# Attention in a six-stage kernel: two heads for each maxima unit, three score banks, one exponential for each bank

**Trace summary.** One profiled execution on the slowest core, in us unless ns is written; L12 is line 12 of the kernel. 1 busy time (PEld: TensorE's weight loads), 2 busy tenths in 40 slices (PEclk: granted clock), 3 DMA queues, 4 the chain that ended last, 5 costly groups with the idle time before them and its releaser, 6 DMA issues. The chain is left out here.

```text
span 2469.9 us, 30940 instructions
## 1 busy us (share of the span) xinstructions
PE 2148.0 (87%) x10481; PEld 1558.9 (63%) x10482; DVE 1371.0 (56%) x2208; ACT 739.0 (30%) x1156; POOL 461.5 (19%) x394
## 2 busy tenths in 40 slices
PE   2899999899996999999998777776399898999894
PEld 1344444344334788888885555554299898899893
DVE  6766766666744232232325999998444344444441
ACT  1044544444464121211113211111233233333330
POOL 5010111001000000000003777771102202220211
PEclk7578988887997999999999999998699999999997
DMA  7513532342301101010002233333324424442433
GB/s 192 110 55 48 103 75 58 74 89 54 51 3 51 52 0 51 0 51 0 0 0 62 70 83 81 82 71 142 136 91 120 105 68 121 121 131 77 120 74 90
DMA packets 77511, 182.91 MB, mean 74 GB/s; under 512 B 9480, under 2 KB 15848, under 8 KB 77320
## 3 DMA queue, kind: packets, MB, share of 16 engines
q1 hardware_dynamic: 68424, 160.20, 24.4%
q0 software_dynamic: 8960, 20.98, 4.5%
HBM read 143.39 MB, written 41.94 MB: 75 GB/s over the span
## 5 line engine op out<-in xcount | busy, mean ns | idle before, releaser
L483 DVE TENSOR_REDUCE a_maxima<-a_ring 128x1 f32<-128x512 f32 x512 | 342.0, 687 | 132.4 <-PE a_ring L636 131.8
L397 ACT ACTIVATE a_weights<-a_score_ps 128x1024 f32<-128x1024 f32 x256 | 253.1, 1022 | 366.8 <-PE a_score_ps L660 366.8
L1403 PE MATMUL c_y<-c_kv_hi,c_toeplitz 128*128 128x512 f32 x576 | 212.2, 452 | 70.8 <-DVE c_kv_lo L1290 70.0
L1021 DVE TENSOR_TENSOR f_inter<-f_silu,f_gu_ps 128x512 f32<-128x512 f32 x64 | 44.0, 687 | 321.6 <-ACT f_silu L940 321.6
L1938 PE MATMUL e_unit<-e_x_hi,e_gu_hi 128*128 (+1 forms) x1024 | 179.1, 298 | 30.4 <-issue 30.4
L1873 DVE TENSOR_TENSOR e_inter<-e_silu,e_unit 128x256 f32<-128x256 f32 (+1 forms) x128 | 57.0, 446 | 254.4 <-PE e_unit L1938 201.1
L1403 PEld LDWEIGHTS c_y<-c_kv_hi,c_toeplitz 128*128 128x128 f32 x576 | 117.1, 208 | 123.5 <-issue 87.8
L1938 PEld LDWEIGHTS e_unit<-e_x_hi,e_gu_hi 128*128 128x128 f32 x1024 | 158.2, 195 | 41.4 <-issue 32.8
L636 PE MATMUL a_ring<-a_stack0k,a_stack0q 62*128 62x512 f32 x256 | 144.0, 583 | 42.2 <-DMA a_stack0k<-mask_rows 24.4
L1938 PE MATMUL e_unit<-e_x_lo,e_gu_hi 128*128 (+1 forms) x1024 | 178.2, 297 | 1.0 <-issue 1.0
L1938 PE MATMUL e_unit<-e_x_hi,e_gu_lo 128*128 (+1 forms) x1024 | 178.4, 297 | 0.0
(11 more groups left out here) (245 smaller groups left out, 4019.3 us busy)
## 6 DMA issues: line engine op xcount, KB each, us to landing
r_raw<-in_experts SPq DMA_DIRECT2D x64, 768.0 KB, 4.3
c_toeplitz<-k_split SPq DMA_DIRECT2D x32, 512.0 KB, 5.0
f_raw<-in_ffn SPq DMA_DIRECT2D x16, 768.0 KB, 6.4
qk_hi<-a_qk_hi SPq DMA_DIRECT2D x8, 1024.0 KB, 4.4
qk_lo<-a_qk_lo SPq DMA_DIRECT2D x8, 1024.0 KB, 7.4
c_x_rows<-in_ctx_rows SPq DMA_DIRECT2D x32, 256.0 KB, 2.6
a_ctx_raw<-in_ctx SPq DMA_DIRECT2D x8, 512.0 KB, 8.3
a_stack0q<-qk_hi SPq DMA_DIRECT2D x32, 128.0 KB
```

Of the source, the lines that this page charges most:

```text
L397: act.activation(weights[:, s % 2, 2 * u:2 * u + 2, :], score_ps[:, u, :, :], ACT.Exp, scale=SCALE).then_inc(exp_done, 1)
L483: dve.tensor_reduce(maxima[:, h * TC + tc:h * TC + tc + 1], ring[:, place % 2, :], AX.X, ALU.max).then_inc(taken, 1)
L1021: dve.tensor_tensor(inter[:, par, :], silu[:, par, :], gu_ps[:, bank(g, t, m), 1, :], ALU.mult).then_inc(mult_done, 1)
L1403: mm = pe.matmul(y_ps[:, par, lc, :], toeplitz[:, slot, part, cols], products[:, par, mc, :], start=(mc == k == 0), stop=(mc == lc and k = ...
```

**Old kernel.**

| what | value |
|---|---|
| median of the runs | 2457.24 us |
| profiled execution: its span | 2469.9 us |
| TensorE busy | 2148.0 us (87%) |
| VectorE busy | 1371.0 us (56%) |
| ScalarE busy | 739.0 us (30%) |
| 300 to 400 us: TensorE, VectorE, ScalarE busy; granted clock | 91.58, 69.90, 44.39 us; 0.87 |
| 400 to 500 us: the same | 90.98, 63.97, 40.04 us; 0.81 |
| 700 to 750 us: the same | 48.13, 12.50, 36.48 us; 1.00 |

**Computes.**

```python
q = einsum('oc,bct->bot', Wq, target) + bq      # target = layernorm(x); k and v from source = ctx
q, k, v = (r.reshape(b, 16, 16, 512) for r in (q, k, v))
dot = einsum('bhdt,bhds->bhts', q, k) / sqrt(16)
mask = target_mask[:, :, :, None] * source_mask[:, :, None, :]
dot = mask * dot - (1.0 - mask) * 1e6
amap = softmax(dot, axis=-1) * mask
x = x + einsum('bhts,bhds->bhdt', amap, v).reshape(b, 256, 512)
```

**Change tried.** The attention is written out for all batches instead of in loops with registers. A ring unit has two banks and there are two units (before: two single banks). A maxima unit holds two heads of one block of 128 queries, whose matmuls use rows 0 to 49 and 64 to 113, and one reduction reads both banks. The scores have three banks, and each has an exponential of its own; the weighted sums have one bank instead of two. The rows for the maxima follow the mask rows directly, so that nothing has to be zeroed. ScalarE does the normalising and the mask rows, which VectorE did; the splits take a whole tile in one instruction; the weights are loaded from ScalarE's queue; the bias of the values is masked ahead on GpSimd. The unread matmul stays, in front of the first score pair of a step.

```diff
-ROWS_MAX = ROWS_HEAD - 2
+ROWS_MAX = ROWS_MASK
+ROWS_ALL = ROWS_MAX + 2
+LEAD = HEADS
...
-        ring = ctx.enter_context(nc.psum_tensor("a_ring", [P, 2, T], F32))
-        score_ps = ctx.enter_context(nc.psum_tensor("a_score_ps", [P, 2, 2, T], F32))
-        pv_ps = ctx.enter_context(nc.psum_tensor("a_pv_ps", [P, 2, T], F32))
+        UNITS, BANKS = 2, 3
+        ring = ctx.enter_context(nc.psum_tensor("a_ring", [P, UNITS, 2, T], F32))
+        score_ps = ctx.enter_context(nc.psum_tensor("a_score_ps", [P, BANKS, T], F32))
+        pv_ps = ctx.enter_context(nc.psum_tensor("a_pv_ps", [P, T], F32))
...
+        SCORE_STEPS = B * HEADS
+        STEPS = range(-LEAD, SCORE_STEPS + 6)
+        PAIRS_BATCH = 2 * HEADS
+        SPLIT_AT, QK_AT, QK_FIRST, V_AT, OUT_AT = 3, (6, 7), (1, 2), 0, 4
...
+            def split_tgt(b):
+                act.wait_ge(shift_done, 1 if b == 0 else 2)
+                if b:
+                    act.wait_ge(tgt_lo_done, b)
+                for cc in range(CC):
+                    t = CC * b + cc
+                    act.activation(normed[:, cc, :], residual[:, t, :], ACT.Identity, bias=shift[:, t:t + 1], scale=rstd[:, t:t + 1]).then_inc(norm_done, 1)
+                act.wait_ge(norm_done, CC * (b + 1))
+                act.activation(tgt_hi[:, :, :], normed[:, :, :], ACT.Copy).then_inc(tgt_hi_done, 1)
...
+            def exps(step, u):
+                if u == 0 and step >= 2:
+                    act.wait_ge(pv_done, step - 1)
+                pair = 2 * step + u
+                act.wait_ge(score_full, pair + 1)
+                for half in range(2):
+                    act.activation(weights[:, step % 2, 2 * u + half, :], score_ps[:, (2 * pair + half) % BANKS, :], ACT.Exp,
+                                   scale=SCALE).then_inc(exp_done, 1)
+
+            def take_weighted(quad):
+
+                act.wait_ge(pv_done, 4 * quad + 4)
+                if quad >= 2:
+                    act.wait_ge(taken, place["quads", (quad - 2) // 4, (quad - 2) % 4 // 2] + 1)
+                act.activation(pv_sb[:, quad % 2, :], pv_ps[:, :], ACT.Copy).then_inc(pv_evac, 1)
...
+            for step in STEPS:
+                b, h = divmod(step, HEADS)
+                if has_scores(step):
+                    exps(step, 0)
+                if h % 4 == 1 and 0 <= step - 5 < SCORE_STEPS:
+                    take_weighted((step - 5) // 4)
+                if has_scores(step):
+                    exps(step, 1)
...
+            def take_max(m, i):
+                h, tc = m % HEADS, 2 * (m % 2) + i
+                pair = slice(h // 2 * 2, h // 2 * 2 + 2)
+                dve.wait_ge(full, place["max", m, i] + 1)
+                dve.tensor_reduce(maxima[:, pair, tc], ring[:, slot_of(("max", m, i)), :, :], AX.X, ALU.max).then_inc(taken, 1)
...
+            def maxima_scores(m, i):
+
+                b, h = divmod(m, HEADS)
+                q, k = stack[b % 2]
+                tc = 2 * (m % 2) + i
+                if h % 8 == 0 and i == 0:
+                    pe.wait_ge(stacked[h // 8], 256 * (b + 1))
+                unit_free(("max", m, i))
+                for half in range(2):
+                    rows = slice(ROWS_HEAD * half, ROWS_HEAD * half + ROWS_MAX)
+                    mm = pe.matmul(ring[:, slot_of(("max", m, i)), half, :], q[rows, h // 2, tc * P:(tc + 1) * P], k[rows, h // 2, :], start=True, stop=True)
+                mm.then_inc(full, 1)
...
+            def scores(step, u):
+
+                b, h = divmod(step, HEADS)
+                q, k = stack[b % 2]
+                sc, tile, pair = h % TC, h // TC * 2 + u, 2 * step + u
+                if h % 8 == 0 and u == 0:
+                    pe.wait_ge(nmax_placed[h // 8], 32 * (b + 1))
+                if pair:
+                    pe.wait_ge(exp_done, 2 * pair - 1)
+                if u == 0:
+                    pe.matmul(score_ps[:, 2 * pair % BANKS, :], w_hi[:, 0, 0, 0:P], w_hi[:, 0:2, :, :].rearrange("p n c o -> p (n c o)")[:, 0:T],
+                              start=True, stop=True)
+                for half in range(2):
+                    rows = slice(ROWS_HEAD * half, ROWS_HEAD * half + ROWS_ALL)
+                    mm = pe.matmul(score_ps[:, (2 * pair + half) % BANKS, :], k[rows, tile, sc * P:(sc + 1) * P], q[rows, tile, :], start=True, stop=True)
+                mm.then_inc(score_full, 1)
...
+            for step in STEPS:
+                if step == 0:
+                    pe.wait_ge(ones_placed, 4 * 16)
+                for i in range(2):
+                    if has_maxima(step):
+                        maxima_scores(step + LEAD, i)
+                    if has_scores(step):
+                        scores(step, i)
+                if has_scores(step - 1):
+                    weighted(step - 1)
```

More of the change, by code:

```diff
@@ L164, in attention @@
[L164 to L217, removed]
+        SCORE_STEPS = B * HEADS
+        STEPS = range(-LEAD, SCORE_STEPS + 6)
+        PAIRS_BATCH = 2 * HEADS
+        SPLIT_AT, QK_AT, QK_FIRST, V_AT, OUT_AT = 3, (6, 7), (1, 2), 0, 4
+        def has_maxima(step):
+            return step + LEAD < SCORE_STEPS
@@ new lines, in has_scores, with extra_of @@
+        def has_scores(step):
+            return 0 <= step < SCORE_STEPS
+        def extra_of(step):
+            b, h = divmod(step, HEADS)
+            if h == V_AT and 0 <= b < B - 1:
+                return "v", b + 1
+            at = QK_AT if b >= 0 else QK_FIRST
+            if h in at and b + 2 < B:
+                return "qk", b + 2, at.index(h)
+            if h == OUT_AT and 0 < b:
+                return "out", b - 1
+            if h == 2 and 0 < b:
+                return "quads", b - 1, 1
+            if h == 10 and 0 <= b < B:
+                return "quads", b, 0
+            for g in range(2):
+                done = divmod(step + LEAD - 8 * (g + 1), HEADS)
+                if done[1] == 1 and 0 <= done[0] < B:
+                    return "turn", done[0], g
+            return None
@@ L323, in _ @@
-            batch(Pass(0, 0))
-            batch(Pass(1, 1))
-            with sp.Fori(1, (B - 4) // 2) as i:
-                batch(Pass(2 * i, 0))
-                batch(Pass(2 * i + 1, 1))
-            for b in range(B - 4, B - 1):
-                batch(Pass(b, b % 2))
+                stack_heads(0, g)
+            for par in range(2):
+                for half in range(2):
+                    src = dram["mask_rows"][0, 4:6, :].unsqueeze(1).broadcast_to([2, TILE_ST, T])
+                    row = ROWS_HEAD * half + ROWS_MAX
+                    sp.dma_start(stack[par][1][row:row + 2, :, :].bitcast(F32), src).then_inc(ones_placed, 16)
@@ L331, in _ @@
+            store_qk(1)
+            stack_heads(1, 0)
+            place_maxima(0, 0)
+            stack_heads(1, 1)
+            place_maxima(0, 1)
+            for b in range(1, B):
+                if b + 1 < B:
+                    store_qk(b + 1)
+                    stack_heads(b + 1, 0)
+                place_maxima(b, 0)
+                if b + 1 < B:
+                    stack_heads(b + 1, 1)
+                place_maxima(b, 1)
         @block.gpsimd
@@ new lines, in _ @@
+            for n in range(2):
+                split_qk(0, n)
+            deviations(range(CC, TILES))
+            split_src(1)
+            split_tgt(1)
+            for step in STEPS:
[6 more added lines that the diff above has]
+                    exps(step, 1)
+                if h == SPLIT_AT and 0 <= b and b + 2 < B:
+                    split_src(b + 2)
+                    split_tgt(b + 2)
+                if h == (QK_AT if b >= 0 else QK_FIRST)[1] + 1 and b + 2 < B:
+                    for n in range(2):
+                        split_qk(b + 2, n)
@@ new lines, in take_qk @@
+            def take_qk(b, n):
+                dve.wait_ge(ctx_landed, 32 * (b + 1))
+                if b:
+                    dve.wait_ge(qkl_done, 2 * (b - 1) + n + 1)
+                dve.wait_ge(full, place["qk", b, n] + 1)
+                for cc in range(CC):
+                    op = dve.scalar_tensor_tensor(qk[:, n, cc, :], ring[:, slot_of(("qk", b, n)), cc, :], bias[:, n, cc:cc + 1],
+                                                  mask_all[:, :], ALU.add, ALU.mult)
+                op.then_inc(taken, 1)
@@ new lines, in take_out, with statistics @@
+            def take_out(b):
+                tiles = residual[:, CC * b:CC * (b + 1), :]
+                dve.wait_ge(full, place["out", b] + 1)
+                dve.tensor_tensor(tiles, ring[:, slot_of(("out", b)), :, :], tiles, ALU.add).then_inc(taken, 1)
+            def statistics(b):
+                dve.wait_ge(taken, place["out", b] + 1)
+                for t in range(CC * b, CC * (b + 1)):
+                    dve.bn_stats(next_stats[:, t, :], residual[:, t, :]).then_inc(next_stats_done, 1)
@@ L525, in _ @@
-            split(0)
             for n in range(3):
@@ L583, in _ @@
-            batch(Pass(0, 0))
-            batch(Pass(1, 1))
```

(132 more changed lines are left out.)

483 lines of the change are left out of this document (145 added, 338 removed).

**Estimate beforehand.** The prediction took no attention engine as always full, TensorE waiting by turns for VectorE's maxima and ScalarE's exponentials. Savings of 40, 22, about 9 and about 8 us, less about 4, made 75 us: 2382 us, between 2325 and 2435.

**Effect.** Run time stayed within half a per cent, up by 0.4%.

The changed kernel took 2471.43 us, the median of ten runs (2460.59 to 2476.65), the kernel before 2458.68 us beside it (2455.25 to 2471.22): a ratio of 1.004, with a 95% interval of 1.0021 to 1.006. In a later comparison, beside other runs of before, the same kernel came out at 1.0011 (0.9972 to 1.005). The change is thus worth nothing, or costs some tenths of a per cent. The forecast was 2382 us.

What follows compares the result with a forecast made beforehand.

Steps and rivals of the forecast that it cites:

- The reductions: Attention maxima on VectorE: 512 reductions of 0.687 us become 256 of about 1.22, its step share 2.75 to 2.44 us.
- The plain step: Attention step without extra work: 3.2 us for 3.64; about 90 at the higher clock save 0.45 us each, 40 us.
- The last batch: End of the attention, taken as bound by the exponentials: loses about 4 us.
- The clock: Attention steps with maxima at the lower clock: 22 of them save 1 us each, 22 us together.
- The start: Start without zeroing, mask rows on ScalarE: saves about 8 us; the first batch's 64 reductions save about 9.
- The other side: Attention: normalising, whole-tile splits and single weighted bank delay TensorE, half clock mostly, kernel near 2500 us; 0.12 for slower.

Runs made afterwards that it cites:

- the second traces: The changed kernel and the kernel before, neither edited, each traced a second time: spans of 2456.0 us and 2460.1 us.

**Why the prediction was wrong.**

The prediction was 75 us faster, 2382 us; measured was a ratio of 1.004 (1.0021 to 1.006), at 2471.43 us.

The main cause is TensorE's own order in a step. TensorE works its matmuls in order, and at full clock it was already without a gap to speak of in a plain step, one with maxima and scores and no extra work. The rewrite took a fifth of VectorE's work in the attention away, but it left the unread 128-row matmul (its result goes into a score bank and is never read) in front of the first score pair and put a wait for the first exponential in front of the second, as there are three score banks for four. The plain step stayed where it was, 3.54 us for 3.57, 0.51 us of it now a wait. With the unread matmul moved behind that first pair, into the wait, a plain step took 2.91 us and the kernel 2421.19 us, a ratio of 0.9842 to before; with it left out, 2.92 us, 2416.37 us and 0.9809. With half of each exponential left out, a plain step took 3.32 us and the kernel 2412.07 us, 0.982 of before. So both, the unread matmul and the exponential, are on that chain. The first and the third of these kernels also had less time at half clock in their traces than the changed kernel (125 and 97 us for 206), which by estimate is most of what they gained; the second had more (225), and its attention was 25 us shorter all the same. That the wait comes of the third bank is read from the code and the trace; no run had four score banks.

- **The reductions** (forecast 1.22 us each, VectorE's share of a step from 2.75 to 2.44 us): right, 1.220 us measured. But it was not the price of a step. From 150 to 740 us TensorE's weight loads waited 117.9 us for the maxima before, nearly all of it while TensorE still streamed: TensorE itself stood still for them for 8.6 us. For the exponentials it stands still for 58.4 us now.
- **The plain step** (forecast 0.9 + 0.6 + 0.3 + 1.07 + 0.3 = 3.2 us, a gain of 0.45 on 3.64): this is the step that failed. Measured at full clock: 1.03 us from the unread matmul to the first exponential, 0.65 from there to the second pair, 0.43 for that pair, 0.99 weighted, 0.43 maxima, in all 3.53. The 0.84 us of wait that the prediction read behind the weighted matmuls was no time to be gained: it was a weight load's wait, and TensorE streamed through it (the weighted matmuls start at 443.25 us, the next matmul at 444.25). I took a place in TensorE's order for 0.3 us; beside the unread matmul it is 0.43 on either side, and 0.34 and 0.24 only where pairs in two row halves follow each other. The forecast also set its own step against the mean of three steps of before (3.64 us), one of them 3.80, where the commonest is 3.57. The 40 us from this term were some 3.
- **The last batch** (forecast 4 us lost, since bound by the exponentials): wrong in kind. These steps have scores and no maxima. Before, four score matmuls went out together, and a step took 2.1 to 2.2 us. Now the second pair waits for the first exponential in front of the weighted matmuls, and it takes 3.10. The last fourteen steps took 47.8 us for 36.5: 11 us lost.
- **The clock** (forecast 22 steps at half clock, saving 1 us each): the first number was what the kernel before had, 24 and 15 of its 128 groups of weighted matmuls in two traces; the changed kernel had 33 in both of its own. The kernel before spent 159 and 116 us at half clock between its first score matmul and its last weighted ones (its score phase, 631.5 and 617.1 us), the changed kernel 206 and 199 (of 638.8 and 635.7). A plain step that takes 3.54 us at full clock takes 5.58 at half, so 1 us more at half clock costs some 1 - 3.54 / 5.58 = 0.37 us: the 47 us more of the first pair of traces cost 17 us, the 83 of the second 31. And a step at half clock went from 6.04 to 5.58, not by 1 us.
- **The start** (forecast 8 us for a start without zeroing and 9 for the reductions of the first batch): the sum was right, 17.9 us, from 119.19 to 101.26 (16.2 in the second traces), but partly by luck. The first maxima matmul came 4.8 us earlier (57.05 to 52.29; 3.6 in the second traces), and from there to the first score matmul it was 13.2 us less (12.6).
- **The other side** (the splits and the single weighted bank hold TensorE up, half clock for most of the attention, 2500 us): the direction was right, the size was not; the time at half clock rose from a quarter to a third of the phase, not to most of it, and the kernel ended at 2471.43 us.

Worked out for the second pair of traces: the start gives about 16 us (119.58 to 103.40), the last batch takes 11, and the rest of the phase takes 587.9 us for 580.6 (635.7 - 47.8 and 617.1 - 36.5), although at 0.37 us for each of 83 us the clock alone would have added 31. So at the same clock it would be some 20 us shorter (23 by this price, 18 if each kernel's time at half clock is priced by its own steps), which is my estimate from these numbers and was not run by itself. Together that is 16 us gained against 11 + 7 lost: what the start and the steps gain, the clock and the last batch take. The medians of the first comparison lie 12.7 us apart on the slower side. The granted clock goes with that: five of the ten executions of the changed kernel took 2473.82 to 2476.65 us at a granted clock of 0.894 to 0.896, and four 2460.59 to 2465.32 us at 0.901 to 0.904. No trace caught one of the longer ones, so in which steps they lose these 12 us is open.

**What to carry to other kernels.**

Lay a step out along the engine that works in order, with each of its waits, before counting what another engine saves: work that is taken off an engine whose wait merely came last uncovers the next wait. Read TensorE's idle time from its matmuls and not from the waits of its weight loads, which can lie under matmuls that still run. A filler matmul that keeps the clock up belongs in a gap of the order, not in front of a link of the chain: the same instruction cost 0.62 us of 3.54 in one place and nothing in the other. When banks are taken from one buffer to deepen another, price the stretch where the second buffer has no work; here the last batch paid 1 us a step.

**What the runs showed of the hardware.**

A 128-row matmul between pairs that use two row halves costs more than its place: 0.86 us from the maxima pair to the score pair behind it with the matmul between them, 0.34 without. No run shows how much of it is the change between the two ways of using the rows.

A weight load can show a wait of 0.84 us for VectorE that costs nothing: in both kernels the matmuls in front of it, eight weighted ones of 1.00 us together, were still running.

The same matmuls in another order get another granted clock, and it can make a shorter step the slower kernel. With the weighted matmuls between the pairs, plain steps were shorter at either clock (3.28 and 5.22 us for 3.54 and 5.58), but 333 us were at half clock for 206, with 125 when the unread matmul alone was moved, and the kernel took 2515.57 us. The last batch without the unread matmul ran at a granted 0.50 with steps of 4.13 us, with it in the gap at 1.00 with 2.67. In the Trainium skill, TensorE: Matmul & The Clock Gate, under What's actually happening, the clock is gated by how busy TensorE has been; those two rows agree in direction, as TensorE got one matmul less a step in the first.

The record of the granted clock and the length of the matmuls fall together. In the trace of the changed kernel the weighted matmuls at 422.24 us take 1.06 us and those at 426.33 take 1.86, behind waits of 0.51 and 0.48 us for ScalarE; the granted clock of 420 to 437 us is 0.69, which puts the fall at about 426.5 us, an estimate from full clock before it and half clock behind.
